# Node layers 1 and 3 of a four-layer graph network in another order of work, x3 of node layer 2 made on two engines

## The diff under test

In node layer 1 the stages of PE, ACT and DVE stand in another order, with other lags: the product f is made and taken in two halves with the turn of h between them, the turn of x stands ahead of the product y, and the normalisation has lag 1 and stands last on ACT. In node layer 2 ACT makes one of the four row blocks of x3 and DVE makes the other three (`rest_of_x3`, with a semaphore of its own). In node layer 3 `Turn` gets two sets of tiles, the turn stands ahead of the product, and the stages behind it have a lag of one step more. The other places in the diff hand `p` to `Turn` or add a wait on the new semaphore.

```diff
@@ -1013,34 +1013,37 @@
-    def __init__(self, pr, ctx, sig, name):
+    def __init__(self, pr, ctx, sig, name, deep=1):
...
-        self.pr, self.sig, self.name = pr, sig, name
-        self.ps = ctx.enter_context(nc.psum_tensor(f"{pr.name}_{name}_ps", [P, 2, SUB, P], F32))
-        self.wide = ctx.enter_context(nc.sbuf_tensor(f"{pr.name}_{name}_wide", [P, SUB, P], F32))
-        self.last = ctx.enter_context(nc.sbuf_tensor(f"{pr.name}_{name}_last", [P, SUB, P], F32))
-
-    def turn(self, pe, t, rows, end=D):
-
+        self.pr, self.sig, self.name, self.deep = pr, sig, name, deep
+        self.ps = [ctx.enter_context(nc.psum_tensor(f"{pr.name}_{name}_ps{p}", [P, 2, SUB, P], F32)) for p in range(deep)]
+        self.wide, self.last = ([ctx.enter_context(nc.sbuf_tensor(f"{pr.name}_{name}_{n}{p}", [P, SUB, P], F32)) for p in range(deep)]
+                                for n in ("wide", "last"))
...
+    def turn(self, pe, t, p, rows, end=D):
...
+        ps = self.ps[p % self.deep]
...
+    def take(self, act, t, p, used, count):
...
+        q = p % self.deep
         reach(act, self.sig[f"{self.name}_turned"], t + 1)
         reach(act, self.sig[used], count)
-        act.activation(self.wide[:, :, :], self.ps[:, 0, :, :], ACT.Copy)
-        act.activation(self.last[:, :, :], self.ps[:, 1, :, :], ACT.Copy).then_inc(self.sig[f"{self.name}_taken"], 1)
-
...
+    def tile(self, pe, p, j, out, w, col, maps):
...
+        q = p % self.deep
...
-        pe.matmul(rows[:, :, 0:96], self.wide[:, j, :], weights[:, :, 0:96], start=True, stop=True)
-        return pe.matmul(rows[:, :, 96:D], self.last[:, j, :], weights[:, :, 96:D], start=True, stop=True)
+        pe.matmul(rows[:, :, 0:96], self.wide[q][:, j, :], weights[:, :, 0:96], start=True, stop=True)
+        return pe.matmul(rows[:, :, 96:D], self.last[q][:, j, :], weights[:, :, 96:D], start=True, stop=True)
@@ -1216,34 +1219,35 @@
...
-            def product_f(t, p):
+            def product_f(t, p, tiles):
                 reach(pe, sig["x_turn_taken"], t + 1)
-                for j in range(SUB):
+                for j in tiles:
 
                     reach(pe, sig["f_taken"], SUB * t + j - 1)
-                    x_turn.tile(pe, j, f_ps[:, j % 2, 0:2 * D], w, D, 2).then_inc(sig["f_product"], 1)
-
-            rolled(pe, T, [(turn_h, 0), (product_f, 3), (product_y, 0), (turn_x, 2)], 4)
+                    x_turn.tile(pe, p, j, f_ps[:, j % 2, 0:2 * D], w, D, 2).then_inc(sig["f_product"], 1)
+
+            rolled(pe, T, [(lambda t, p: product_f(t, p, (0, 1)), 3), (turn_h, 0), (lambda t, p: product_f(t, p, (2, 3)), 3),
+                           (turn_x, 2), (product_y, 0)], 4)
...
         @block.scalar
         def _(act):
-            def take_f(t, p):
+            def take_f(t, p, tiles):
                 reach(act, sig[f"stored{p}"], dma_count(t - 4, p, 32, 4))
-                for j in range(SUB):
+                for j in tiles:
...
-            rolled(act, T, [(normalise, 2), (lambda t, p: h_turn.take(act, t, "y", t), 0), (take_f, 3),
-                            (lambda t, p: norm.root(act, t, p), 1), (lambda t, p: x_turn.take(act, t, "f_product", SUB * t), 2)], 4)
+            rolled(act, T, [(lambda t, p: take_f(t, p, (0, 1)), 3), (lambda t, p: h_turn.take(act, t, p, "y", t), 0),
+                            (lambda t, p: take_f(t, p, (2, 3)), 3), (lambda t, p: norm.root(act, t, p), 1),
+                            (lambda t, p: x_turn.take(act, t, p, "f_product", SUB * t), 2), (normalise, 1)], 4)
...
-            rolled(dve, T, [(add, 0), (base, 5), (lambda t, p: norm.make_bias(dve, t, p), 2), (residual, 1)], 4)
+            rolled(dve, T, [(add, 0), (residual, 1), (base, 4), (lambda t, p: norm.make_bias(dve, t, p), 1)], 4)
...
                 reach(sp, sig["x3"], t + 1)
+                reach(sp, sig["x3_rest"], t + 1)
...
@@ -1400,10 +1407,8 @@
             def make_x3(t, p):
                 q = p % 2
                 reach(act, sig[f"x3_stored{q}"], dma_count(t - 2, q, 16))
-                for j in range(SUB):
-                    ins = act.activation(x3[q][:, j, :], z[p][:, j, :], ACT.Identity, bias=bias[q][:, 0, j:j + 1],
-                                         scale=scale[q][:, 0, j:j + 1])
-                ins.then_inc(sig["x3"], 1)
+                act.activation(x3[q][:, 0, :], z[p][:, 0, :], ACT.Identity, bias=bias[q][:, 0, 0:1],
+                               scale=scale[q][:, 0, 0:1]).then_inc(sig["x3"], 1)
 
             def take_f(t, p):
                 q = p % 2
...
+                reach(dve, sig["x3_rest"], t - 1)
                 reach(dve, sig["minus"], 2 * t + 2)
                 reach(dve, sig["scale"], t + 1)
                 dve.tensor_tensor(bias[q][:, :, :], minus[q][:, :, :], scale[q][:, :, :], ALU.mult).then_inc(sig["bias"], 1)
+
+            def rest_of_x3(t, p):
+
+                q = p % 2
+                reach(dve, sig[f"x3_stored{q}"], dma_count(t - 2, q, 16))
+                reach(dve, sig["bias"], t + 1)
+                for j in range(1, SUB):
+                    ins = dve.tensor_scalar(x3[q][:, j, :], z[p][:, j, :], scale[q][:, 0, j:j + 1], bias[q][:, 0, j:j + 1],
+                                            ALU.mult, ALU.add)
+                ins.then_inc(sig["x3_rest"], 1)
 
             def row(t, p, j):
...
-            rolled(dve, T, [(step, 0, 2)], 4)
+            rolled(dve, T, [(step, 0, 2), (rest_of_x3, 3)], 4)
...
         y_ps = ctx.enter_context(nc.psum_tensor("n3_y", [P, SUB, 256], F32))
-        turn = Turn(pr, ctx, sig, "turn")
+        turn = Turn(pr, ctx, sig, "turn", 2)
...
-            rolled(sp, T, [(lambda t, p: sums.load_index(sp, t, p), 0), (load_x, 1), (store, 6)], 4)
+            rolled(sp, T, [(lambda t, p: sums.load_index(sp, t, p), 0), (load_x, 1), (store, 7)], 4)
...
             def turn_att(t, p):
                 reach(pe, sig["attended"], t + 1)
-                reach_gate(pe, sig["turn_taken"], t, sig["pe_gate"])
-                turn.turn(pe, t, att[p % 2])
-
-            rolled(pe, T, [(product, 1), (turn_att, 0)], 4)
+                reach_gate(pe, sig["turn_taken"], t - 1, sig["pe_gate"])
+                turn.turn(pe, t, p, att[p % 2])
+
+            rolled(pe, T, [(turn_att, 0), (product, 1)], 4)
...
-            rolled(act, T, [(lambda t, p: norm.root(act, t, p), 2), (lambda t, p: turn.take(act, t, "y", t), 0), (normalise, 3)], 4)
+            rolled(act, T, [(lambda t, p: norm.root(act, t, p), 3), (lambda t, p: turn.take(act, t, p, "y", t - 1), 0), (normalise, 4)], 4)
...
-            rolled(dve, T, [(attend, 0), (lambda t, p: norm.make_bias(dve, t, p), 2), (residual, 1)], 4)
+            rolled(dve, T, [(attend, 0), (residual, 2), (lambda t, p: norm.make_bias(dve, t, p), 3)], 4)
```

More of the change, by code:

```diff
@@ L1025, in turn @@
+    def turn(self, pe, t, p, rows, end=D):
+        ps = self.ps[p % self.deep]
         for j in range(SUB):
-            pe.transpose(self.ps[:, 0, j, :], rows[:, j, 0:P], self.pr.ident[:, :])
+            pe.transpose(ps[:, 0, j, :], rows[:, j, 0:P], self.pr.ident[:, :])
         for j in range(SUB):
-            mm = pe.transpose(self.ps[:, 1, j, :], rows[:, j, end - P:end], self.pr.ident[:, :])
+            mm = pe.transpose(ps[:, 1, j, :], rows[:, j, end - P:end], self.pr.ident[:, :])
         mm.then_inc(self.sig[f"{self.name}_turned"], 1)
-    def take(self, act, t, used, count):
+    def take(self, act, t, p, used, count):
+        q = p % self.deep
@@ L1033, in take @@
         reach(act, self.sig[f"{self.name}_turned"], t + 1)
         reach(act, self.sig[used], count)
-        act.activation(self.wide[:, :, :], self.ps[:, 0, :, :], ACT.Copy)
-        act.activation(self.last[:, :, :], self.ps[:, 1, :, :], ACT.Copy).then_inc(self.sig[f"{self.name}_taken"], 1)
-    def tile(self, pe, j, out, w, col, maps):
+        act.activation(self.wide[q][:, :, :], self.ps[q][:, 0, :, :], ACT.Copy)
+        act.activation(self.last[q][:, :, :], self.ps[q][:, 1, :, :], ACT.Copy).then_inc(self.sig[f"{self.name}_taken"], 1)
@@ L1218, in turn_h @@
                 reach_gate(pe, sig["h_turn_taken"], t, sig["pe_gate"])
-                h_turn.turn(pe, t, h[p % 2])
+                h_turn.turn(pe, t, p, h[p % 2])
             def product_y(t, p):
@@ L1224, in product_y @@
                 for j in range(SUB):
-                    mm = h_turn.tile(pe, j, y_ps[:, j, 0:D], w, 0, 1)
+                    mm = h_turn.tile(pe, p, j, y_ps[:, j, 0:D], w, 0, 1)
                 mm.then_inc(sig["y"], 1)
@@ L1230, in turn_x @@
                 reach_gate(pe, sig["x_turn_taken"], t, sig["pe_gate"])
-                x_turn.turn(pe, t, x2[p])
-            def product_f(t, p):
+                x_turn.turn(pe, t, p, x2[p])
+            def product_f(t, p, tiles):
                 reach(pe, sig["x_turn_taken"], t + 1)
-                for j in range(SUB):
+                for j in tiles:
                     reach(pe, sig["f_taken"], SUB * t + j - 1)
```

(19 more changed lines are left out.)

## What the kernel has to compute

```python
x = _layernorm(x + L0(x, ...)); x = _layernorm(x + L1(x, ...))
x = _layernorm(x + L2(x, ...)); x = _layernorm(x + L3(x, ...))
# L1, at the nodes
agg = jax.ops.segment_sum(messages * scale, dst, num_segments=n)
h = x + agg
return concatenate([h_s @ L_s / 8, einsum('nud,uv->nvd', h_v, L_v) / sqrt(32)])
# L2, at the nodes: two maps of x ahead of the edges, a mean behind them
sc = maps of x by Wsc0, Wsc1, times a;  f = maps of x by Wl1_0, Wl1_1, times a
alpha = scal @ Wa * a * inv96            # scal, vec: means over a node's edges
return sc + alpha * concatenate([scal @ Wl2_s, einsum('num,uv->nvm', vec, Wl2_v)]) * a * inv96
# L3, at the nodes: an equivariant norm and two maps ahead of the edges
s_n, v_n = _equiv_layernorm(s, v, gamma_s, beta_s, gamma_v)
s_n @ Ws_src, s_n @ Ws_dst, v_n by Wv_src, v_n by Wv_dst
agg = jax.ops.segment_sum(alpha * message, dst, num_segments=n)   # alpha: softmax over a destination
return node + concatenate([agg_s @ Wps, agg_v by Wpv])

def _layernorm(x, axis=-1, eps=1e-05):
    m = jnp.mean(x, axis=axis, keepdims=True)
    v = jnp.var(x, axis=axis, keepdims=True)
    return (x - m) / jnp.sqrt(v + eps)
```

## Baseline

| | before |
|---|---|
| median of three runs | 7457.0 us (7450.11 to 7459.65) |
| profiled execution, own time | 7461.34 us |
| its span | 7459.5 us |
| mean granted TensorE clock | 0.825 |
| PE, DVE, ACT, POOL busy | 73%, 72%, 50%, 54% |
| DMA moved | 1021.04 MB, mean 137 GB/s |

### Profiler output for the unedited kernel

The page is one execution under the profiler, slowest core; times in us unless marked ns, Lnnn a source line. Parts: engine busy times, 40 slices in busy tenths (PEclk is TensorE's granted clock), DMA queues, the critical chain, the costliest instruction groups (busy, mean ns, idle before and its releaser), DMA issues. The chain is left out here.

```text
span 7459.5 us, 148017 instructions
## 1 busy us (share of the span) xinstructions
PE 5479.8 (73%) x35088; PEld 5064.0 (68%) x35088; DVE 5333.7 (72%) x19242; ACT 3697.1 (50%) x9415; POOL 3991.5 (54%) x4011
## 2 busy tenths in 40 slices
PE   4438999444588677777999466657888888886777
PEld 3438999444488677776998455557777777776776
DVE  1117888699777545444777566659999999997766
ACT  0004555588655366665555599943333333333444
POOL 6775555576566554443665455544444444443665
PEclk6559999656699889998999777778888888887666
DMA  6754555588656455554555577732222222222655
GB/s 129 127 108 128 149 149 150 165 235 233 173 161 164 127 142 150 149 150 123 161 162 157 155 222 222 222 89 68 69 67 68 68 69 67 68 69 74 168 166 151
DMA packets 821348, 1021.04 MB, mean 137 GB/s; under 512 B 232903, under 2 KB 534568, under 8 KB 821150
## 3 DMA queue, kind: packets, MB, share of 16 engines
q1 hardware_dynamic: 623742, 690.26, 32.7%
q0 software_dynamic: 183424, 297.90, 16.8%
q10 hardware_dynamic: 14112, 32.12, 1.4%
HBM read 625.20 MB, written 394.59 MB: 137 GB/s over the span
## 5 line engine op out<-in xcount | busy, mean ns | idle before, releaser
L494 POOL DMA_INDIRECT n_s_rows<-sums,n_s_idx x1568 | 1563.5, 997 | 1152.9 <-DMA n_s_idx<-first 738.8
L381 POOL DMA_INDIRECT l_e_g<-table_a,l_e_gidx x1176 | 1213.7, 1032 | 1437.6 <-DVE l_rows L1918 576.8
L1852 ACT ACTIVATE l_turned<-l_turn_ps 128x384 f32<-128x384 f32 x784 | 371.0, 489 | 934.9 <-PE l_turn_ps L1771 928.6
L429 ACT ACTIVATE l_e_out<-l_e_sums 128x192 f32<-128x192 f32 (+3 forms) x1568 | 487.4, 311 | 333.0 <-PE l_e_sums L421 138.5
L684 PEld LDWEIGHTS l_m_ps<-l_w,l_turned 128*128 128x128 f32 x3920 | 522.5, 191 | 47.8 <-ACT l_turned L732 41.7
L684 PE MATMUL l_m_ps<-l_w,l_turned 128*128 128x96 f32 (+2 forms) x3920 | 553.8, 272 | 1.2
L732 ACT ACTIVATE l_turned<-l_turn_ps 128x384 f32<-128x384 f32 (+1 forms) x784 | 323.6, 436 | 440.1 <-PE l_turn_ps L677 439.3
L1771 PE MATMUL l_turn_ps<-ident,l_tp_msg 128*128 128x128 f32 x2352 | 433.7, 310 | 132.8 <-DVE l_tp_msg L547 110.8
L381 POOL DMA_INDIRECT l_e_g<-table_x,l_e_gidx x392 | 384.4, 981 | 193.8 <-issue 106.1
L381 POOL DMA_INDIRECT l_e_g<-table_c,l_e_gidx x392 | 400.8, 1022 | 129.4 <-issue 129.4
L1104 PE MATMUL n_acc_a<-n_w,n_xa 128*128 128x160 f32 x784 | 224.4, 461 | 332.5 <-DMA n_xb<-in_xT_narrow 327.6
(11 more groups left out here) (264 smaller groups left out, 18081.3 us busy)
## 6 DMA issues: line engine op xcount, KB each, us to landing
l_e_drow<-in_dst_rows SPq DMA_DIRECT2D x392, 257.0 KB, 3.8
table_x<-n_x SPq DMA_DIRECT2D x196, 320.0 KB, 4.0
n_x<-table_x SPq DMA_DIRECT2D x196, 320.0 KB, 3.9
table_a<-n_f SPq DMA_DIRECT2D x196, 320.0 KB, 2.8
sums<-l_e_out SPq DMA_DIRECT2D x98, 384.0 KB
sums<-l_e_out SPq DMA_DIRECT2D x98, 328.0 KB
sums<-l_e_out SPq DMA_DIRECT2D x98, 324.0 KB
table_a<-p_h ACTq DMA_DIRECT2D x98, 320.0 KB, 8.9
```

The costliest lines, as they stand in the source:

```text
L381: pool.indirect_dma_start(out=self.rows_in[k][p][:, j, 0:D], out_offset=None, in_=table, in_offset=bass.IndirectOffsetOnAxis(ap=self.gathe ...
L429: act.activation(self.out[p][:, j, 0:self.width], self.o_ps[k % 2][:, 0:self.width], ACT.Copy).then_inc(self.sig["out_ready"], 1)
L494: pool.indirect_dma_start(out=self.rows[p][:, j, :], out_offset=None, in_=self.sums, in_offset=bass.IndirectOffsetOnAxis(ap=self.idx[p][:, ...
L1852: act.activation(turned[k % 2][:, :], turn_ps[k % 2][:, 0:3 * P], ACT.Copy).then_inc(sig["turn_taken"], 1)
```

## Timing with the edit

Faster: a run takes 6.6% less time than it did.

The changed kernel takes 6969.75 us (median of four runs, 6963.32 to 6978.84) against 7458.32 us before (7450.11 to 7475.18): a ratio of 0.9341, 95% interval 0.9324 to 0.9357.

A forecast was written before the change was run, and what follows sets the result against it. It took PE to bound node layer 1, DMA node layer 2 and POOL node layer 3; savings of 164, 44 and 64 us sum to 272 us, giving 7185 us, between 7110 and 7290 us.

The forecast's parts named there:

- the ring: Node layer 1: PE and ACT wait for each other in turn; the new order keeps PE supplied, 164 us less.
- 6.75 us a step: Node layer 1: PE's own busy time, taken as the pace once PE always has work ready.
- 0.35 us of signalling: Node layer 1: added to PE's own 6.75 us, giving a step of 7.1 us.
- the DMA limit: Node layer 2: DMA at node layer 0's 235 GB/s stops the step at about 6.95 us, 44 us less.
- POOL's gathers as the pace: Node layer 3: with two buffers POOL sets the pace, 3.81 us busy plus 1.06 us of issue; 64 us less.
- the half microsecond added for waits: Node layer 3: about half a microsecond of waits on top of POOL's time, giving a 5.35 us step.
- The danger that was named: Node layer 1: TensorE granted 0.63 instead of 0.94, step 10.4 us, kernel 7512 us; chance of slower 0.04.

## Looking back

### Why the prediction was wrong in size, and right in direction

The main cause of the measured gain is the new order of work in node layer 1. Before, PE and ACT waited for each other in every step, because the turn of x stood behind the y product and f was made in one go through two PSUM halves. These are two of the waits there in the kernel before, from 2700 to 3360 us (total, times, longest):

```profile
ACT n_x_turn_wide L1035 <- PE n_x_turn_ps L1028: 160.0, 76, 2.6
...
PE n_f L1042 <- ACT n_f L1248: 118.3, 75, 1.6
```

With node layer 1 alone put back, the kernel took 7268.5 us instead of 6969.75, a loss of 292 us of the 489 by the ratios to the kernel before. With only the y product put back ahead of the turn of x it took 7178.8 us, and with only the split of f undone 7093.3 us. So both openings of the ring count, the place of the turn most. What the new place of the normalisation and the new order on DVE add was not measured by itself.

**Node layer 1: the mechanism held, the size did not.** The prediction said that the ring would open and that PE's own work would then set the pace, 6.75 us a step plus 0.35 us of signalling, 7.1 us. It measured 5.73 us, with PE busy 440.00 of 440.00 us and no wait of PE left. The step that failed is the 6.75 us, which was PE's *busy time* in the old order and not the work. The same matmuls were booked at 6.52 us a step with the old order put back (granted clock 0.96), at 6.16 us with the y product ahead and at 6.24 us with f in one go (both at 1.00), and at 5.73 us without gaps (1.00). By these figures an estimate is that 0.5 to 0.6 us of the 6.75 went with the clock at its full level and 0.4 to 0.5 us more as the bursts (matmuls without a gap between two waits) ran into each other; the two can't be parted exactly. Two tiles of f show the second part, first before, in a burst of their own, then after:

```profile
3000.34 0.59 PE L1042 MATMUL n_f<-n_w,n_x_turn_wide 128*128 128x192 f32 x2 [0.47 <-ACT n_x_turn_last L1036]
...
3001.32 0.39 PE L1043 MATMUL n_f<-n_w,n_x_turn_last 128*128 128x128 f32 x2
...
3003.28 0.59 PE L1042 MATMUL n_f<-n_w,n_x_turn_wide 128*128 128x192 f32 x2 [1.58 <-ACT n_f L1248]
```

```profile
3005.32 0.49 PE L1045 MATMUL n_f<-n_w,n_x_turn_wide 128*128 128x192 f32 x2
...
3006.42 0.60 PE L1027 MATMUL n_x_turn_ps<-ident,n_x 128*128 128x128 f32 x4
```

Before, they are booked from 3000.34 to 3001.71 us, 1.37 us, with PE idle behind them; after, the next group starts 1.10 us behind their start. The Trainium skill, in "Perfetto Trace Analysis" under "Identifying the Most-Contended Engine", warns that matmul busy share is no good measure of how near TensorE is to its limit. This case's traces agree that it misleads, with 6.75 against 5.73 us booked for the same work. The reason that the Trainium skill gives there is that pipelined instructions look smaller in the trace; here the busy time in the old order was the larger, and the measurement decides. The 0.35 us of signalling did not appear either, since PE always had the next group ready. Together the two terms missed by 1.37 us a step, 134 us over 98 steps, the largest part of the miss.

**Node layer 2: the next limit was read from the wrong pass.** Moving three of four blocks of x3 off ACT was to shorten the step from 7.40 to 6.95 us, where DMA was said to stop it at 235 GB/s. It measured 6.26 us at 263 GB/s, and 6.01 us at 274 GB/s once most of DVE's share of x3 was left out. The step that failed is the DMA limit: the 235 GB/s were what node layer 0 happened to move, and no limit here; there DVE is busy 382 of 420 us. ACT's work fell by 1.19 us a step (6.87 to 5.68) and the step by 1.13, so nearly all of it came through. The waits of node layer 2 before (total, times, longest) had DVE standing for ACT's x3 in every step:

```profile
DVE n_z L1448 <- ACT n_x L1404: 152.3, 73, 3.0
```

After, no wait of DVE for ACT's x3 is left in that window. This layer was not put back alone, so its share of the gain is read from the two traces, and what limits it now (DVE, ACT, the DMA or SP's queue) stays open. The missed 0.69 us a step is 67 us.

**Node layer 3: the mechanism held, one term was too large.** The second buffer was to bring the step from 6.0 to 5.35 us with POOL's gathers as the pace. With one buffer in the changed kernel the time was 7053.6 us, 78 us lost, so the gain needs the buffer; and the step of 5.08 us is POOL's 3.80 us busy plus 1.17 us between issues. Only the half microsecond added for waits was too much: 0.27 us a step, 26 us.

**The danger that was named did not come.** The prediction feared that TensorE would be granted 0.63 of its clock in node layer 1. It was granted 1.00, its upper level of 2.4 GHz, after 0.94; PE's idle time there had fallen from 2.0 us a step to none. The Trainium skill, "TensorE: Matmul & The Clock Gate", section "What's actually happening", says that "the default state is throttled, and activity releases the throttle"; the trace agrees in this direction, as an order with fewer gaps got more clock.

The sum of the three misses, 134 + 67 + 26 = 227 us, is about the 217 us by which the forecast fell short. All three gains were forecast too small, so no miss made up for another.

### What to carry to other kernels

Where no engine is full and the engines wait for each other in turn, sum up the work of each one from a stretch without gaps, not from its busy time in the old order: here a TensorE that waited was booked 6.75 us a step at a granted clock of 0.94, and 5.73 us at 1.00 for the same matmuls once it had no wait. A rate seen in another pass is no limit where another engine of that pass is near full: 235 GB/s stood beside a DVE busy 382 of 420 us, and 263 to 274 GB/s were reached elsewhere. To find what opens a ring, put back one link at a time: here the order of two groups on one engine was worth 201 us, with no instruction added or taken away.

### What the runs showed of the hardware that was not expected

The granted clock rose without any change in the matmuls: 0.94 to 1.00 in node layer 1, 0.79 to 0.91 in node layer 2 and 0.63 to 0.76 in node layer 3. The share of idle time alone does not tell it: PE was idle for 23 to 24% of four windows, and granted 0.63 in node layer 3 before, 0.76 there after, 0.94 in node layer 1 before and 0.96 there with the old order put back into the changed kernel. With the y product ahead of the turn of x it was idle 1.50 us of each 7.66 us step, and granted 1.00. And the DMA engines moved 263 to 274 GB/s at a share of 0.92 to 0.95 in node layer 2, with the same transfers that had stood at 222 GB/s before.
